# Loading x by halves of the partitions instead of halves of the columns

## The chip, the cores and the metric

The kernel runs on all 8 cores of one Trainium2 chip. Each core makes 2 of the 16 images of the output and gets, as its own input, the 10 images that those 2 depend on. The metric is the device time in microseconds (us) of the slowest core. The kernel before has a median of 341.54 us over 3 runs (341.32 to 342.00).

## The reference, cut to what matters

The input x is (16 images, 64 channels, 128, 128), float32. Two layers follow each other:

```
layer 0:  x_ht = dht_2d(x)                       # 2-D Hartley transform of each channel
          out_ht[:, :, :20, :20] = compl_mul2d(x_ht[:, :, :20, :20], w1)   # mixes the channels, mode by mode
          y = dht_2d(out_ht) / (128*128)
          y = gaussian smoothing of y along all four axes (9 taps, images and channels too)
          y = y * (|fftfreq| <= 0.25 along W)
layer 1:  out = prelu(bn1(conv3x3(bn0(y), w1)))
          out = prelu(bn2(conv3x3(out, w2)) + y)
```

Only 20 x 20 modes of each channel are needed, so all of x is read, and very little of it is kept: the smoothing along the images is folded into the first product.

## The kernel before, in words

The program is written engine by engine, with semaphores set by hand, in one block; each engine's order is the order of its code.

**The stage that reads x.** x lies in memory as 32 slices (`NX`), each of two channels: `x[n]` is 128 rows (the image rows, one for each partition) of 2,560 floats (10 images x 2 channels x 128), that is 10,240 bytes a row and 1,310,720 bytes a slice. `ring` is a buffer of `XR = 5` such slices. The SyncE queue (SP) issues every load of this stage, in one fixed order: two small tables (L338, L339), the 32 slices of x through `load(n)`, then `pcol`, `prow` and `f_sb` (L343, L344), five slices of `wmix` through the same `load(n)` into the same ring, and the remaining tables. Before, a slice goes in two transfers by columns, images 0 to 4 and images 5 to 9, each of 128 rows of 5,120 bytes (`X_PIECES`); the last slice of x goes in three (`LAST_PIECES`), so that its last part is small. From slice 5 on, SP waits ahead of each of the two transfers until the same half of the slice five before has been used (`x_lo_ready`, counted by L745).

Each half that lands has a semaphore of its own, `x_in[slot][h]`. `x_pieces(n)` (a generator that ScalarE, VectorE and TensorE all use) gives for each piece its columns, its running number and the semaphore that says it has landed. For each piece,

- ScalarE (ACT) waits for its landing (L491) and writes a rounded copy, `x_hi` (L492);
- VectorE (DVE) subtracts that from the original, `x_lo` (L745), and thereby frees the ring's half;
- TensorE (PE) multiplies `x_hi` by two tables (L993, 10 matmuls a piece) and later `x_lo` by one (L999), adding all 10 images into one PSUM bank.

A slice's result is copied out by ACT (L481), turned by PE (L973) and copied by DVE to `tbuf` (L735). These steps of slice n-1 stand among those of slice n.

**What follows.** When all 32 slices are in `tbuf`, PE makes the modes (L1013), mixes the channels with `wmix` out of the ring (L1030), and goes back to images (L1054, L1078). Then come the two convolutions in 18 steps, with PE, ACT, DVE and POOL passing parts to each other. The output is stored in 16 transfers of 512 KB from `store_rows` (L322), each of 64 partitions, that is one half of them: for image 0 SP issues lower half, upper half, four times, each pair when POOL has filled its rows; at the end SP issues the four lower halves of image 1 while ACT issues the four upper ones.

Of the kernel before, what the change touches and what calls it, by code (L numbers as in the profile page):

```python
# [12 lines left out]
CORES, IMAGES, C, N, K = 8, 16, 64, 128, 20  # L13
# [12 lines left out]
XC, XR, XS = 2, 5, 2  # L26
NX = C // XC
# [95 lines left out]
def conv_seq_kernel(nc, x, wmix, wconv, pcol, prow, fwd, f2tab, cblur, ytab, lift, rowfun, ident, out):  # L123
    with ExitStack() as ctx:
        def sem(name):
            return ctx.enter_context(nc.semaphore(name))

        def sb(name, shape, dt=F32, stack=ctx):
            return stack.enter_context(nc.sbuf_tensor(name, shape, dt))
# [39 lines left out]
        ring = sb("ring", [128, XR, XL], stack=first)  # L169
# [31 lines left out]
        x_lo_ready = sem("x_lo_ready")  # L201
        x_in = [[sem(f"x_in{s}_{h}") for h in range(XS)] for s in range(XR)]
# [73 lines left out]
        def x_pieces(n):  # L276


            for h, (i0, i1) in enumerate(LAST_PIECES if n == NX - 1 else X_PIECES):
                landed = (x_last_in, 16) if h == XS else (x_in[n % XR][h], 16 * (n // XR + 1))  # L280
                yield slice(i0 * XW, i1 * XW), XS * n + h + 1, landed
# [37 lines left out]
        def store_rows(engine, b, t, rows):  # L319

            dst = out[b][:, t * C + rows.start:t * C + rows.stop, :]
            engine.dma_start(dst.rearrange("c h w -> c (h w)"),  # L322
                             obuf[t * C:(t + 1) * C, b, rows].rearrange("p h w -> p (h w)")).then_inc(stored[b], 16)

        @block.sync
        def _(sp):
            def load(n):

                src = x[n] if n < NX else wmix[:, (n - NX) * XL:(n - NX + 1) * XL]
                for h, (i0, i1) in enumerate(LAST_PIECES if n == NX - 1 else X_PIECES):  # L330
                    part = slice(i0 * XW, i1 * XW)
                    if n >= XR and h < XS:

                        sp.wait_ge(x_lo_ready, XS * (n - XR) + h + 1 + (h > 0 and n - XR == NX - 1))
                    landed = x_last_in if h == XS else x_in[n % XR][h]
                    sp.dma_start(ring[:, n % XR, part], src[:, part]).then_inc(landed, 16)

            sp.dma_start(fwd_sb[:, :], fwd).then_inc(fwd_in, 16)  # L338
            sp.dma_start(ident_sb[:, :], ident).then_inc(ident_in, 16)  # L339
            for n in range(NX):  # L340
                load(n)
            for dst, src in ((pcol_sb[:, :], pcol), (prow_sb[:, :, :], prow)):
                sp.dma_start(dst, src).then_inc(norm_in, 16)  # L343
            sp.dma_start(f2_sb[:, :], f2tab).then_inc(f2_in, 16)  # L344
            for n in range(NX, NX + WCUT):
                load(n)
            for dst, src in ((w_f[:, :, :, :], wconv), (rowfun_sb[:, :, :], rowfun)):
                sp.dma_start(dst, src).then_inc(prep_in, 16)
            for dst, src in ((cblur_sb[:, :], cblur), (ytab_sb[:, :], ytab), (lift_sb[:, :], lift)):
                sp.dma_start(dst, src).then_inc(consts_in, 16)  # L350


            for part in range(FILL):
                sp.wait_ge(mid_ready, part + 1)
                rows = slice(part * C // FILL, (part + 1) * C // FILL)
                for t in range(2):
                    store_rows(sp, 0, t, rows)

            sp.wait_ge(last_mid_ready, FILL)
            sp.wait_ge(cols_out[0], G * B)  # L360
            for part in range(FILL):
                store_rows(sp, B - 1, 0, slice(part * C // FILL, (part + 1) * C // FILL))
            for b, count in enumerate((2 * FILL, 2 * FILL)):
                sp.wait_ge(stored[b], 16 * count)
# [110 lines left out]
        def _(act):  # L475
            def take_rows(n):

                act.wait_ge(x_used, n + 1)
                if n >= 2:
                    act.wait_ge(turned, n - 1)  # L480
                act.activation(rows_sb[:, n % 2], bank[0:BF, n % 2, 0:XW], ACT.Copy).then_inc(rows_ready, 1)  # L481
# [4 lines left out]
            for n in range(NX):  # L486
                if n >= 2:

                    act.wait_ge(x_used, n - 1)
                for part, _, landed in x_pieces(n):  # L490
                    act.wait_ge(*landed)  # L491
                    act.activation(x_hi[:, n % 2, part], ring[:, n % XR, part], ACT.Copy).then_inc(x_hi_ready, 1)  # L492
                if n > 0:
                    take_rows(n - 1)
# [13 lines left out]
            for k in range(KH // 2):  # L508

                act.wait_ge(mix_full, k + 1)  # L510
                for p in range(2):
                    rows = slice(p * C, (p + 1) * C)
                    src = flat[rows, 2 * k * MIX_ROW:(2 * k + 2) * MIX_ROW].rearrange("q (i n) -> q i n", i=2)
                    src = src[:, :, 0:KH * MG].rearrange("q i (j m) -> q i j m", m=MG)
# [845 lines left out]
```

## Time and profile before

| what | value |
|---|---|
| median of 3 runs | 341.54 us |
| the profiled execution | 339.72 us, its span 338.1 us on its slowest core (core 7) |
| spans of the 8 cores | 335.5 to 338.1 us |
| PE, PEld busy | 293.2 us (87%), 280.8 us (83%) |
| DVE, ACT, POOL busy | 240.9, 213.9, 112.0 us |
| read from HBM, written | 50.87 MB, 8.39 MB |
| TensorE's granted clock, mean | 0.966 to 0.972 |

The span is the time from the first instruction to the last on one core; the profiled execution's own time is 1.6 us longer than its longest span. A page of the profile gives the busy time of each engine, then the same in 40 slices of the span (here 8.45 us each): a digit is the busy share in tenths. The row PEclk is the granted clock of TensorE in tenths of full speed, DMA is the mean busy share of the core's 16 DMA engines, and GB/s is what they moved.

### The profile page before, as it was taken

The page shows a single profiled execution, that of the slowest core. Times are in us where ns is not written, and L with a number is a line of the kernel's source. Part 1 is how long each engine was busy: PE and PEld are TensorE (multiplying, and loading weights), DVE is VectorE, ACT ScalarE, POOL GpSimd, SP SyncE. Part 2 cuts the span into 40 slices and gives each one's busy share as a digit, 9 for nine tenths or more (in the row PEclk, how much of TensorE's full clock was granted, in tenths as well). Part 3 has the DMA queues.
Part 4 walks back from the last instruction along what each step waited for, and adds up shares of the span by engine and source line. Part 5 has one row for each costly group of instructions (what it writes and reads, how often), then busy time and mean ns, then how long its engine had stood idle before and what let it go on. Part 6 is the DMA issues. An engine that isn't in the chain of part 4 may idle for free.

```text
span 338.1 us, 6915 instructions; the slowest of 8 cores (335.5 to 338.1 us)
## 1 busy us (share of the span) xinstructions
PE 293.2 (87%) x2322; PEld 280.8 (83%) x2322; DVE 240.9 (71%) x350; ACT 213.9 (63%) x318; POOL 112.0 (33%) x124
## 2 busy tenths in 40 slices
PE   0799998999998999999997999999999999968500
PEld 0799988998998989899987898999999998958500
DVE  0578887887897888656475248998886887979600
ACT  2667766767767767111126469799998998857610
POOL 8000000000000000031883038466465469997500
PEclk9999999999999999999999799999999999997955
DMA  5999999999999999997000000000000026650078
GB/s 140 330 337 334 334 336 342 320 319 344 336 330 346 333 319 320 337 329 258 3 2 2 1 0 2 2 0 4 0 2 0 3 46 159 172 126 0 3 189 307
DMA packets 13546, 59.70 MB, mean 177 GB/s; under 512 B 1740, under 2 KB 2504, under 8 KB 12488
## 3 DMA queue, kind: packets, MB, share of 16 engines
q1 hardware_dynamic: 13192, 57.16, 52.4%
q10 hardware_dynamic: 320, 2.10, 1.8%
q8 instruction: 20, 0.33, 0.4%
q14 instruction: 14, 0.11, 0.1%
HBM read 50.87 MB, written 8.39 MB: 175 GB/s over the span
## 4 chain that ended last, share of the span: by engine, by line
PE 36%; DMA 33%; DVE 7%; POOL 7%; ACT 6%; issue 5%; SPq 0%; POOLq 0%; DVEq 0%; ACTq 0%
DMA ring<-in_x_dram 33%; PE bank L1162 8%; PE bank L1112 7%; PE bank L1030 7%; PE bank L1148 3%; PE bank L1013 3%; DVE x_lo L745 3%; ACT x_hi L492 3%; PE bank L1078 3%; PE bank L1187 2%; POOL v_f L384 2%; ACT obuf L602 1%; PE bank L1124 1%; POOL v_f L382 1%; POOL pq L392 1%
## 5 line engine op out<-in xcount | busy, mean ns | idle before, releaser
L745 DVE TENSOR_TENSOR x_lo<-ring,x_hi 128x1280 fp32r<-128x1280 f32 (+1 forms) x65 | 95.0, 1467 | 17.7 <-ACT x_hi L492 17.0
L492 ACT ACTIVATE x_hi<-ring 128x1280 fp32r<-128x1280 f32 (+1 forms) x65 | 81.7, 1259 | 39.8 <-DMA ring<-in_x_dram 39.3
L993 PE MATMUL bank<-x_hi,fwd_split 128*80 128x256 f32 x640 | 86.2, 285 | 15.4 <-ACT x_hi L492 15.2
L993 PEld LDWEIGHTS bank<-x_hi,fwd_split 128*80 128x80 f32 x640 | 77.5, 151 | 19.6 <-issue 19.5
L298 POOL TENSOR_TENSOR xx<-hbuf 64x40 f32<-64x40 f32 (+1 forms) x8 | 2.7, 337 | 141.2 <-ACT hbuf L502 138.3
L1162 PE MATMUL bank<-v_hi,w_hi 128*128 128x256 f32 x144 | 43.0, 298 | 6.3 <-DVE v_lo L857 3.4
L602 ACT ACTIVATE obuf<-y,coef 64x256 f32<-64x256 f32 (+2 forms) x59 | 41.3, 700 | 8.1 <-DVE y L885 7.6
L999 PE MATMUL bank<-x_lo,fwd_split 128*80 128x256 f32 x320 | 44.5, 285 | 0.0
L1162 PE MATMUL bank<-v_hi,w_lo 128*128 128x256 f32 x144 | 41.0, 285 | 0.0
L1162 PE MATMUL bank<-v_lo,w_hi 128*128 128x256 f32 x144 | 40.8, 284 | 0.0
L999 PEld LDWEIGHTS bank<-x_lo,fwd_split 128*80 128x80 f32 x320 | 37.6, 149 | 0.0
L1162 PEld LDWEIGHTS bank<-v_hi,w_hi 128*128 128x128 f32 x144 | 27.7, 193 | 7.6 <-issue 7.3
L382 POOL TENSOR_TENSOR v_f<-act_f 128x512 f32<-128x512 f32 x18 | 22.3, 1240 | 25.2 <-DVE act_f L842 25.2
L1162 PEld LDWEIGHTS bank<-v_lo,w_hi 128*128 128x128 f32 x144 | 27.9, 193 | 0.3
L392 POOL TENSOR_TENSOR pq<-m 128x256 f32<-128x256 f32 x18 | 19.0, 1055 | 27.1 <-ACT m L626 26.6
L1162 PEld LDWEIGHTS bank<-v_hi,w_lo 128*128 128x128 f32 x144 | 27.7, 192 | 0.0
L857 DVE TENSOR_TENSOR v_lo<-v_f,v_hi 128x1024 fp32r<-128x1024 f32 x18 | 26.0, 1443 | 1.4 <-ACT v_hi L615 1.0
L842 DVE SCALAR_TENSOR_TENSOR act_f<-neg,coef,bank 128x512 f32<-128x512 f32 x18 | 13.4, 743 | 15.4 <-ACT neg L596 15.3
L1030 PE MATMUL bank<-xx,ring 128*128 128x112 f32 x200 | 22.5, 275 | 0.0
L1030 PEld LDWEIGHTS bank<-xx,ring 128*128 128x128 f32 x200 | 22.4, 192 | 0.0
L735 DVE COPY tbuf<-bank 128x160 f32<-128x160 f32 x32 | 14.4, 449 | 10.0 <-PE bank L973 10.0
L615 ACT ACTIVATE v_hi<-v_f 128x1024 fp32r<-128x1024 f32 x18 | 19.0, 1057 | 2.2 <-PE bank L1187 1.6
(128 smaller groups left out, 505.6 us busy)
## 6 DMA issues: line engine op xcount, KB each, us to landing
ring<-in_x_dram SPq DMA_DIRECT2D x63, 640.0 KB, 16.8
ring<-in_wmix_dram SPq DMA_DIRECT2D x10, 640.0 KB, 19.0
out_dram<-obuf SPq DMA_DIRECT2D x12, 512.0 KB, 5.7
out_dram<-obuf ACTq DMA_DIRECT2D x4, 512.0 KB, 10.9
w_f<-in_wconv_dram SPq DMA_DIRECT2D x1, 768.0 KB
f_sb<-in_f2tab_dram SPq DMA_DIRECT2D x1, 487.0 KB, 17.3
ring<-in_x_dram SPq DMA_DIRECT2D x1, 384.0 KB, 15.9
prow_sb<-in_prow_dram SPq DMA_DIRECT2D x1, 320.0 KB, 16.5
```

Source lines behind the costliest of these rows:

```text
L382: pool.tensor_tensor(v[:, :, 0:4:3, :], a[:, :, 0:N].rearrange("p e (h s) -> p e s h", s=2), a[:, :, 2:2 + N].rearrange("p e (h s) -> p e ...
L392: pool.tensor_tensor(pq[:, :, 0], m12[:, :, 0], m12[:, :, 1], ALU.add)
L492: act.activation(x_hi[:, n % 2, part], ring[:, n % XR, part], ACT.Copy).then_inc(x_hi_ready, 1)
L602: last = act.activation(dst, src, ACT.Copy, scale=sign)
L615: last = act.activation(v_hi[:, at:at + 4], v_f[:, (G * b + j) % AR], ACT.Copy)
L745: dve.tensor_tensor(x_lo[:, n % 2, part], ring[:, n % XR, part], x_hi[:, n % 2, part].bitcast(F32), ALU.subtract).then_inc(x_lo_ready, 1)
L857: last = dve.tensor_tensor(v_lo[:, at:at + 4], v_f[:, n % AR], v_hi[:, at:at + 4].bitcast(F32), ALU.subtract)
L993: pe.matmul(full, fwd_split[:, t, i * NF:i * NF + BF], x_hi[:, n % 2, i * XW:(i + 1) * XW], start=i + t == 0, stop=False)
L999: last = pe.matmul(full, fwd_split[:, 0, i * NF:i * NF + BF], x_lo[:, n % 2, i * XW:(i + 1) * XW], start=False, stop=i == BI - 1)
L1030: last = pe.matmul(flat[:, at:at + MIX_WIDE], ring[:, n % XR, m * 128:(m + 1) * 128], xx[cut][:, x_at:x_at + MIX_WIDE], start=True, stop=True)
L1112: last = pe.matmul(bank[:, z_bank(b, n), 0:12 * NP], w[:, 2 * kh + t, :], v[:, 12 * k + t:12 * k + t + 12, :], start=m == 0, stop=m == len ...
L1162: last = pe.matmul(halves[m], w[:, 2 * m + t, :], v[:, at:at + 4, m, :], start=t == 0 and k == 0 and m == ms[0], stop=t == 1 and k == 2 an ...
```

## The change

Every slice of x but the last (31 of 32) is still loaded by two transfers of 655,360 bytes. The two are now cut by partitions: rows 0 to 63, and rows 64 to 127, each with its whole 10,240 bytes. They are issued behind each other on SP's queue and count on the same two semaphores as before. SP waits once for a slot, for the whole of the slice five before, and then issues both. ACT waits for both halves ahead of the first piece of a slice, and for none ahead of the second; the pieces that ACT, DVE and PE work on are still cut by columns. The last slice of x and the slices of `wmix` are loaded as before.

```
--- before.py
+++ after.py
@@ -327,6 +327,14 @@
             def load(n):
 
                 src = x[n] if n < NX else wmix[:, (n - NX) * XL:(n - NX + 1) * XL]
+                if n < NX - 1:
+
+                    if n >= XR:
+                        sp.wait_ge(x_lo_ready, XS * (n - XR) + XS)
+                    for h in range(XS):
+                        rows = slice(h * C, (h + 1) * C)
+                        sp.dma_start(ring[rows, n % XR, :], src[rows, :]).then_inc(x_in[n % XR][h], 16)
+                    return
                 for h, (i0, i1) in enumerate(LAST_PIECES if n == NX - 1 else X_PIECES):
                     part = slice(i0 * XW, i1 * XW)
                     if n >= XR and h < XS:
@@ -488,7 +496,11 @@
 
                     act.wait_ge(x_used, n - 1)
                 for part, _, landed in x_pieces(n):
-                    act.wait_ge(*landed)
+                    if n < NX - 1 and part.start == 0:
+                        for half in x_in[n % XR]:
+                            act.wait_ge(half, 16 * (n // XR + 1))
+                    elif n == NX - 1:
+                        act.wait_ge(*landed)
                     act.activation(x_hi[:, n % 2, part], ring[:, n % XR, part], ACT.Copy).then_inc(x_hi_ready, 1)
                 if n > 0:
                     take_rows(n - 1)
```

## Rows read from the trace of the kernel before

**Rows 1.** The page: busy share of PE and DMA, and GB/s, in 40 slices.

```profile
PE   0799998999998999999997999999999999968500
DMA  5999999999999999997000000000000026650078
GB/s 140 330 337 334 334 336 342 320 319 344 336 330 346 333 319 320 337 329 258 3 2 2 1 0 2 2 0 4 0 2 0 3 46 159 172 126 0 3 189 307
```

**Rows 2.** Chain of waits, in order of time: start us, us, what.

```profile
112.64 1.50 DVE x_lo L745
114.21 16.92 DMA ring<-in_x_dram
131.21 1.29 ACT x_hi L492
...
135.32 2.35 PE bank L993 x20
137.68 0.14 PE bank L973 x2
137.82 1.18 PE bank L999 x10
```

**Rows 3.** Stretches: length us, busy us of engines, PEclk, DMA share, GB/s.

```profile
20.00:130.00 110.00, 105.34 (x890) 101.60 (x889) 91.61 (x83) 77.78 (x84) 0.00 (x0) 1.00 0.99 333
290.00:300.00 10.00, 7.25 (x59) 6.90 (x58) 9.27 (x10) 8.08 (x13) 9.59 (x9) 1.00 0.86 206
300.00:322.00 22.00, 15.17 (x108) 14.50 (x106) 17.54 (x22) 14.09 (x23) 15.26 (x16) 0.92 0.01 4
```

**Rows 4.** DMA issues: xcount, KB each, median us from issue to landing.

```profile
ring<-in_x_dram SPq DMA_DIRECT2D x63, 640.0 KB, 16.8
```

**Rows 5.** Waits in total: engine, line, what it waited for, us, times, longest.

```profile
ACT x_hi L492 <- DMA ring<-in_x_dram: 39.3, 54, 2.8
```

**Rows 6.** By line: xcount, ns min/median/max, first and last start us.

```profile
L492 ACT ACTIVATE x_hi<-ring x65: 633/1277/1281, 9.0 to 135.4; 128x1280 fp32r<-128x1280 f32 x63, 128x768 fp32r<-128x768 f32 x1, 128x512 fp32r<-128x512 f32 x1
L481 ACT ACTIVATE rows_sb<-bank x32: 356/361/381, 16.6 to 139.1; 80x256 f32<-80x256 f32 x32
L745 DVE TENSOR_TENSOR x_lo<-ring,x_hi x65: 679/1492/1495, 10.4 to 136.8; 128x1280 fp32r<-128x1280 f32 x63, 128x768 fp32r<-128x768 f32 x1, 128x512 fp32r<-128x512 f32 x1
L735 DVE COPY tbuf<-bank x32: 437/448/459, 19.1 to 140.2; 128x160 f32<-128x160 f32 x32
L336 SPq DMA_DIRECT2D ring<-in_x_dram x65: 327/328/1735, 2.0 to 118.5; - x65
```

**Rows 7.** Stores of image 0 and moved GB/s in 40 slices of 276 to 301 us.

```profile
276.32 19.53 SPq L322 DMA_DIRECT2D out_dram<-obuf  x8
GB/s 0 0 210 210 210 210 197 315 236 105 13 0 0 210 210 210 210 197 315 223 105 0 170 223 223 210 118 328 288 131 0 170 223 210 210 79 354 315 144 0
```

**Rows 8.** Stretches around the four pairs of image 0 (columns as in rows 3).

```profile
277.50:280.00 2.50, 2.50 (x24) 2.50 (x23) 2.41 (x3) 2.35 (x5) 2.36 (x3) 1.00 1.02 203
277.50:282.40 4.90, 4.18 (x36) 4.01 (x35) 3.38 (x3) 4.72 (x8) 4.49 (x6) 1.00 0.90 214
284.20:289.20 5.00, 5.00 (x44) 5.00 (x43) 4.93 (x6) 4.64 (x8) 5.00 (x6) 1.00 0.87 210
290.00:294.90 4.90, 4.35 (x37) 4.19 (x36) 4.84 (x7) 4.04 (x7) 4.90 (x6) 1.00 0.89 216
295.70:300.60 4.90, 2.70 (x23) 2.52 (x22) 3.64 (x4) 3.59 (x5) 4.49 (x5) 1.00 0.89 217
```

**Rows 9.** The last stores, both halves at once from two queues; their issues.

```profile
322.48 5.84 SPq L322 DMA_DIRECT2D out_dram<-obuf  x4
322.54 5.86 ACTq L322 DMA_DIRECT2D out_dram<-obuf  x4
323.60:326.00 2.40, 0.00 (x0) 0.00 (x0) 0.00 (x0) 0.00 (x0) 0.00 (x0) 0.50 1.05 212
328.00:336.00 8.00, 0.00 (x0) 0.00 (x0) 0.00 (x0) 0.00 (x0) 0.00 (x0) 0.50 1.00 369
```

## The prediction, made before the changed kernel was run

> **What bounds the kernel now.** I read the page's row of 40 slices first. It shows two kernels behind each other: for about 18 slices the DMA engines are full at some 335 GB/s, and after that they are nearly idle while PE is full [rows 1]. The change touches only the first part, so the question is what sets the pace there. Next I read the chain of waits. There one piece repeats: a transfer of x of about 17 us, then one copy to x_hi, then one subtraction, then the next transfer, which that subtraction allowed [rows 2]. The 17 us are not the price of one transfer: 640 KB at 333 GB/s is 1.97 us. They are a queue: the ring holds five slices, and a new transfer stands behind the other ones in it, with a median of 16.8 us to its landing [rows 4]. The stretch from 20 to 130 us confirms it: the DMA engines are busy 0.99 of the time and move 333 GB/s [rows 3]. So a slice of 1,310,720 bytes takes 1.3107 MB / 333 GB/s = 3.94 us.
>
> Then I asked how far the engines are from that pace. PE needs for a slice 2.35 + 0.14 + 1.18 = 3.67 us [rows 2]. DVE needs 2 x 1.49 + 0.45 = 3.43 us and ACT 2 x 1.28 + 0.36 = 2.92 us [rows 6]. All are below 3.94 us, PE by only 7%. ACT's 54 waits for a landing, 39.3 us in all, say the same from the other side: data is late, not the engines [rows 5]. The stage is bound by the rate of the transfers, and all that follows it starts after its end.
>
> **The change part by part.**
>
> The bytes, the number of transfers and the queue are the same: 62 transfers of 640 KB (31 slices), 31 x 1.3107 = 40.63 MB, now 40.63 / 333 = 122.0 us. What is new is that one transfer reaches only half of the partitions. No load of this trace does so, but the stores do, each from 64 partitions (with 8,192 bytes a row). They are the nearest rows.
>
> One half alone: in the first 2.5 us of a pair of stores the DMA engines are all busy (share 1.02), and yet they move only 203 GB/s [rows 8]; the 40 slices of that stretch show a steady 210 [rows 7]. The start of the last stores, where the lower halves go alone, gives 212 at a share of 1.05 [rows 9]. So 64 partitions pass 203 to 212 GB/s, and the 16 DMA engines spend the rest of their busy time waiting. Both halves at once: when the lower halves from SP's queue and the upper ones from ACT's are under way together, the same engines at a share of 1.00 move 369 GB/s [rows 9]. The limit thus belongs to each half, not to the engines or the stores.
>
> The changed loads stand between these two. They come from one queue, lower, upper, lower, upper, so at each moment the DMA engines work on the same transfer or on neighbouring ones. The stores of image 0 have just this form, four pairs of lower and upper on SP's queue [rows 7]. A pair moves 214, 210, 216 and 217 GB/s, with the engines busy 0.90, 0.87, 0.89 and 0.89 of the stretch [rows 8]. Those idle edges are the start and the end of a lone pair; in a stream the next transfer is always queued [rows 4], and they go. So I divide: 214/0.90 = 238, 210/0.87 = 241, 216/0.89 = 243, 217/0.89 = 244, mean 241 GB/s. That is a little over one half's 210 because some engines run ahead into the next half: the slice after the first half shows 315 [rows 7]. I take 241 GB/s, since this row has the same order, queue and halves. The ends are 210 GB/s (all engines always on one half) and 333 GB/s (the halves overlap well enough that the present rate is back).
>
> Cost: 40.63 MB / 241 = 168.6 us against 122.0 us, **+46.6 us**. At the ends: 40.63 / 210 = 193.5, +71.5 us; and 0.
>
> Below nothing: can the rows of 10,240 bytes be a gain? No row shows a load of that form, so I bound it by what stands next: if the transfers were faster, PE would set the pace at 3.67 us a slice, 31 x (3.94 - 3.67) = -8.4 us at most. I take 0, since half the partitions at full engine share is already a loss in every row that has it.
>
> The Trainium skill, "SBUF — State Buffer", section "Door 1: The DMA port swizzle", has a rule on this. It says that partitions 0 to 63 reach 8 of the 16 ports and measured 196 GB/s at 1 MiB, and, under "Can I just issue two DMAs to hit both halves?", that two transfers of one half each gain only 6% together, since they serialize. For one half the trace agrees (203 to 212). For two at once it does not: 369 GB/s in the last stores. By the page the stream would be 196 x 1.06 = 208 GB/s, 40.63 / 208 = 195.3 us, +73 us; that is the first rival below, which has its own price from rows.
>
> The waits. SP now issues a slice's lower half only when the whole slice five before is used, one subtraction (1.49 us) later than before, and then two issues of 0.33 us [rows 6]. What is queued behind it is only further loads. The cover is the queue of about 17 us ahead of each new transfer [rows 4], so I cost it at 0; with that cover gone it would be 31 x 1.49 = 46 us. ACT now waits for both halves ahead of a slice's first piece. Behind ACT's wait stand its copies L492 and L481, and DVE and PE wait for these. Since both halves are then there, the second piece follows at once: 2.92 us of ACT, 3.43 of DVE and 3.67 of PE in a slice time of 1.3107 / 0.241 = 5.44 us. All fit, so 0. The last slice of x and wmix keep their form, so the chain from 131 us on [rows 2] moves as a whole and keeps its length. Late next is still the DMA.
>
> Sum against the profiled execution: 339.72 + 46.6 = 386.3 us. The median of the runs is 341.54, 0.5% above that execution; on it, 341.5 + 46.6 = 388 us.
>
> **The rivals.**
>
> *Lockstep.* All DMA engines stay on the same half, since each takes the transfers in the same order and the slower half holds all. For it: four slices of 210 in each pair [rows 7]. Against: the 315 behind them. Time: 341.5 + 71.5 = 413 us.
>
> *The halves fall out of step and the loss is gone (the other side).* Once some engines are a whole half ahead of others, both halves are always under way, as in the last stores with 369 GB/s [rows 9]. It decides from the point at which the stream passes 333 GB/s, the present rate: then the change costs nothing, or gains. For it: a queue of ten transfers gives room to drift, and a pair ends faster than it begins [rows 7]. Against: the 369 needed two queues, and an order that is fixed keeps engines that share a half together. Time 341.5 us, within 3 us to either side. A gain from the longer rows alone would also end here, down to 333 us.
>
> *PE loses its clock.* At 5.44 us a slice PE works 3.67/5.44 = 0.67 of the time. In the stretch of 300 to 322 us it worked 15.17/22 = 0.69, and the mean granted clock was 0.92 [rows 3], so some of it at 1.2 instead of 2.4 GHz. If the whole stage ran at the lower level, a slice would take 7.34 us of PE, which then is the bound: 31 x 7.34 = 227.5, +105.5 us, 447 us. Against: at 290 to 300 us PE worked 0.73 with a clock of 1.00, and a slower PE would be busy all the time.
>
> **How the numbers follow.** The partial overlap has a chance of 0.50; its own range is 225 to 290 GB/s, that is 180.6 to 140.1 us, times of 400 down to 360 us. Lockstep 0.24, out of step 0.16 (0.05 faster, 0.06 same, 0.05 slower), a gain from longer rows 0.05 (0.03 faster, 0.02 still slower), the clock 0.05. About 0.2% (0.7 us) is what a measurement of this kernel can tell from no change. So faster 0.08, same 0.06, slower 0.86. For the range I leave out the gains, most of the cases without loss, and the clock: 342 to 418 us.
>
> **What would show it.** In the stretch from 20 to 130 us: DMA share near 0.99 as now, and about 241 GB/s instead of 333, with a PE busy share near 0.67 and PEclk still 1.00. The median from issue to landing grows from 16.8 to some 5 x 5.44 - 4.3 = 23 us (five slices less a slice's 1.29 + 2 x 1.50 us from landing to release). ACT's wait for x grows by about the 47 us. The later stages keep their lengths. The prediction is wrong if the rate stays above 290 or falls to 210 GB/s with the share still full, or if the share falls: then SP's later issue, which I cost at 0, would be the cause.

## The result, and the profile after

The changed kernel takes 403.7 us (median of 6 runs) against 341.5 us for the kernel before in the same sessions: 1.178 times as long, 95% interval 1.173 to 1.182. In two of the six runs, and in one of two in experiment 4, cores of one die had a lower granted clock and took longer; the ratio is taken without them, and the median of the other four here is 402.3 us, 60.8 us more than before. The profiled execution has a span of 402.5 us on its slowest core, core 2. Lines of the changed kernel are numbered some 12 higher: L492, L745, L993, L999 are now L504, L757, L1005, L1011.

The page, with a slice of 10.06 us each (before: [rows 1]):

```profile
PE   0574976775887777695899997999999999977800
PEclk9998799899888898989899999999999999998965
DMA  6999999999999999999999000000000001771057
GB/s 146 213 222 215 214 223 215 216 221 214 222 217 222 217 221 218 224 220 222 339 323 328 5 2 2 1 2 2 0 3 2 0 2 28 178 177 40 2 137 280
```

Where the row of GB/s stood at some 335 it stands at 213 to 224, for 18 slices, and comes back to some 320 to 340 as soon as the last slice of x and wmix are loaded, which kept their form. The DMA engines are as full as before. PE now waits, and its granted clock drops again and again.

The same stretch as in [rows 3], one short one within it, and two around the end of the loads (length, busy us of PE, PEld, DVE, ACT, POOL, PEclk, DMA share, GB/s):

```profile
20.00:130.00 110.00, 79.77 (x579) 76.04 (x579) 59.74 (x55) 48.78 (x55) 0.00 (x0) 0.89 1.01 218
38.00:45.00 7.00, 5.75 (x28) 5.78 (x29) 3.34 (x3) 3.84 (x5) 0.00 (x0) 0.51 0.99 215
193.00:199.00 6.00, 4.06 (x24) 4.06 (x23) 2.90 (x2) 5.11 (x6) 0.00 (x0) 0.72 1.02 387
199.00:205.00 6.00, 5.91 (x51) 5.39 (x49) 3.69 (x5) 0.76 (x2) 0.00 (x0) 1.00 0.96 308
```

The chain of waits has the old form, a transfer of x, a copy, now two subtractions, the next transfer; but a transfer lands 24.6 us after its issue, not 16.9 [rows 2]. At its end one run of 20 matmuls takes 4.09 us, and the next 2.36:

```profile
166.83 1.50 DVE x_lo L757
...
168.89 24.58 DMA ring<-in_x_dram
...
193.56 1.28 ACT x_hi L504
...
194.97 4.09 PE bank L1005 x20
...
200.38 2.36 PE bank L1005 x20
...
202.88 1.19 PE bank L1011 x10
```

The median to landing [rows 4], ACT's waits [rows 5] and the copies' first and last start [rows 6]:

```profile
ring<-in_x_dram SPq DMA_DIRECT2D x63, 640.0 KB, 23.8
```

```profile
ACT x_hi L504 <- DMA ring<-in_x_dram: 107.1, 31, 6.7
```

```profile
L504 ACT ACTIVATE x_hi<-ring x65: 615/1261/1273, 12.4 to 198.1; 128x1280 fp32r<-128x1280 f32 x63, 128x768 fp32r<-128x768 f32 x1, 128x512 fp32r<-128x512 f32 x1
```

So the time went like this on the slowest cores of the two profiled executions. The last copy to x_hi starts at 198.1 us, not at 135.4: +62.7 us, in the loads. From there to the end of the last products with x_lo it is 204.07 - 198.1 = 6.0 us, before 139.00 - 135.4 = 3.6 us [rows 2, 6]: +2.4. The rest, 402.5 - 204.07 = 198.4, was 199.1 us: -0.7. Together 64.4 us, the difference of the two spans (402.5 - 338.1).

### The profile page after: what moved, and what is told of

The parts are those of the page before. It is cut to its first block, busy times and chain, and to the rows that moved or that the text cites. A ratio compares the mean times of both kernels' runs of the same rounds, so it can differ in the third digit from the quotient of the medians.

```text
span 402.5 us, 6889 instructions; the slowest of 8 cores (397.3 to 402.5 us)
## 1 busy us (share of the span) xinstructions
PE 309.2 (77%) x2322; PEld 295.1 (73%) x2322; DVE 240.9 (60%) x350; ACT 210.0 (52%) x318; POOL 112.0 (28%) x124
## 4 chain that ended last, share of the span: by engine, by line
DMA 40%; PE 31%; DVE 8%; POOL 6%; issue 5%; ACT 5%; SPq 1%; POOLq 0%; DVEq 0%; ACTq 0%
DMA ring<-in_x_dram 40%; PE bank L1174 7%; PE bank L1042 6%; PE bank L1124 5%; DVE x_lo L757 4%; PE bank L1160 3%; PE bank L1090 3%; PE bank L1025 2%; ACT x_hi L504 2%; PE bank L1199 2%; PE bank L1005 2%; POOL v_f L392 2%; ACT obuf L614 1%; PE bank L1136 1%; POOL v_f L390 1%
## 5 line engine op out<-in xcount | busy, mean ns | idle before, releaser
L1005 PE MATMUL bank<-x_hi,fwd_split 128*80 128x256 f32 x640 | 96.6, 314 | 62.8 <-ACT x_hi L504 62.8
L1005 PEld LDWEIGHTS bank<-x_hi,fwd_split 128*80 128x80 f32 x640 | 89.0, 172 | 69.2 <-issue 69.0
L757 DVE TENSOR_TENSOR x_lo<-ring,x_hi 128x1280 fp32r<-128x1280 f32 (+1 forms) x65 | 92.7, 1468 | 77.6 <-ACT x_hi L504 77.6
L504 ACT ACTIVATE x_hi<-ring 128x1280 fp32r<-128x1280 f32 (+1 forms) x65 | 78.0, 1247 | 107.1 <-DMA ring<-in_x_dram 107.1
L1011 PE MATMUL bank<-x_lo,fwd_split 128*80 128x256 f32 x320 | 46.8, 295 | 0.0
L1011 PEld LDWEIGHTS bank<-x_lo,fwd_split 128*80 128x80 f32 x320 | 40.1, 158 | 0.0
L400 POOL TENSOR_TENSOR pq<-m 128x256 f32<-128x256 f32 x18 | 17.8, 988 | 26.7 <-ACT m L638 26.2
## 6 DMA issues: line engine op xcount, KB each, us to landing
ring<-in_x_dram SPq DMA_DIRECT2D x63, 640.0 KB, 23.8
```

The costliest lines, as they stand in the source:

```text
L400: pool.tensor_tensor(pq[:, :, 0], m12[:, :, 0], m12[:, :, 1], ALU.add)
L757: dve.tensor_tensor(x_lo[:, n % 2, part], ring[:, n % XR, part], x_hi[:, n % 2, part].bitcast(F32), ALU.subtract).then_inc(x_lo_ready, 1)
L1005: pe.matmul(full, fwd_split[:, t, i * NF:i * NF + BF], x_hi[:, n % 2, i * XW:(i + 1) * XW], start=i + t == 0, stop=False)
L1011: last = pe.matmul(full, fwd_split[:, 0, i * NF:i * NF + BF], x_lo[:, n % 2, i * XW:(i + 1) * XW], start=False, stop=i == BI - 1)
```

## The experiments

Each is an edit of the changed kernel, shown as the lines that replace its two transfers unless said otherwise; where the number of transfers of a slice changes, the counts that are waited for change with it. GB/s and DMA share are those of the stretch from 20 to 130 us of the slowest core.

**1. The waits alone.**

```
-                    for h in range(XS):
-                        rows = slice(h * C, (h + 1) * C)
-                        sp.dma_start(ring[rows, n % XR, :], src[rows, :]).then_inc(x_in[n % XR][h], 16)
+                    for h, (i0, i1) in enumerate(X_PIECES):
+                        part = slice(i0 * XW, i1 * XW)
+                        sp.dma_start(ring[:, n % XR, part], src[:, part]).then_inc(x_in[n % XR][h], 16)
```

> The slices are cut by columns again (two transfers of 128 rows of 5,120 bytes), but SP still waits once for the whole slot and ACT still waits for both transfers ahead of the first piece. Theory (the halves of the partitions are the limit): 341.5 us within 1, and 333 GB/s in the stretch of 20 to 130 us, as before the change. Rival (the coarser waits cost the time): about 404 us, with a DMA share below 0.95.

Measured: 343.2 us, ratio 1.0048 (1.0010 to 1.0086), and the full rate:

```profile
20.00:130.00 110.00, 104.24 (x883) 100.95 (x882) 89.19 (x82) 73.33 (x82) 0.00 (x0) 1.00 0.99 334
```

The waits are not where the 61 us went. Here they are not free either: 0.5%, some 1.6 us. The chain of this kernel suggests a reason. From 128 us to the modes it holds no transfer any more, only PE, without a gap:

```profile
130.78 2.55 PE bank L1005 x20
133.34 0.14 PE bank L985 x2
133.48 1.19 PE bank L1011 x10
134.66 2.36 PE bank L1005 x20
137.02 0.14 PE bank L985 x2
137.16 1.19 PE bank L1011 x10
138.35 2.35 PE bank L1005 x20
```

PE has only 7% of slack in this stage. When each slice is given to it a piece later, it may fall behind the loads and have work left over at their end. This is a reading, not shown: the chains of experiments 2 and 10 also end with PE alone (from 128.8 and 113.7 us), and these two lose nothing.

**2. One transfer of 128 long rows.**

```
+                    sp.dma_start(ring[:, n % XR, :], src[:, :]).then_inc(x_in[n % XR][0], 16)
...
+                        act.wait_ge(x_in[n % XR][0], 16 * (n // XR + 1))
```

(The counts of the semaphore that x no longer uses are lowered where wmix waits on it.)

> Each slice but the last goes in one transfer of 128 rows of 10,240 bytes; waits as in the changed kernel. Theory (halves): the long rows cost nothing, 333 GB/s and 341.5 us within 2. Rival (rows of 10,240 bytes are slow in themselves): about 219 GB/s and 404 us.

Measured: 340.5 us, ratio 0.998 (0.9958 to 1.0002).

```profile
20.00:130.00 110.00, 104.63 (x894) 102.23 (x893) 89.77 (x83) 75.39 (x84) 0.00 (x0) 1.00 1.00 335
```

Rows of 10,240 bytes are not slow. With the whole height in one transfer, the rate is that of before. The waits are those of experiment 1, and here no loss is left of them.

**3. Halves with short rows.**

```
+                    for h in range(XS):
+                        rows = slice(h * C, (h + 1) * C)
+                        for i0, i1 in X_PIECES:
+                            part = slice(i0 * XW, i1 * XW)
+                            sp.dma_start(ring[rows, n % XR, part], src[rows, part]).then_inc(x_in[n % XR][h], 16)
```

> Halves of the partitions as in the changed kernel, but with rows of 5,120 bytes: four transfers a slice, two to the lower 64 partitions and then two to the upper. Theory (halves): as slow as the changed kernel, 219 GB/s (210 to 225) and 400 to 410 us. Rival (long rows): 333 GB/s and 341.5 us.

Measured: 401.9 us, ratio 1.178 (1.173 to 1.183).

```profile
20.00:130.00 110.00, 80.18 (x589) 76.21 (x589) 60.81 (x56) 49.72 (x56) 0.00 (x0) 0.91 1.03 220
```

The length of a row plays no part in the loss: with the old row length it is all there.

**4. Even and odd rows.** Each transfer still has 64 rows of 10,240 bytes, in the same queue, with the same waits; only which rows has changed.

```
-                        rows = slice(h * C, (h + 1) * C)
+                        rows = slice(h, 128, XS)
```

> As the changed kernel, but a slice's two transfers take the even and the odd rows, so each reaches partitions over the whole height, still 64 rows of 10,240 bytes. Theory A (the limit belongs to a half of the partitions, 0 to 63 or 64 to 127): both halves are in use at all times, 325 to 335 GB/s, 342 to 346 us. Theory B (the limit is in how 64 rows are dealt to the 16 DMA engines: two engines always write to the same few partitions): the rate stays at 215 to 240 GB/s and the time at 390 to 404 us.

Measured: 341.3 us, beside 341.0 for the kernel before (one run, so it has no interval).

```profile
20.00:130.00 110.00, 105.28 (x897) 102.53 (x896) 91.64 (x84) 74.75 (x84) 0.00 (x0) 1.00 1.00 337
```

This is the pair that settles it: 337 against 218 GB/s, by one line. A transfer of 64 rows is as fast as one of 128 when its rows lie over the whole height, and theory B's forecast of an unchanged rate fails. Its picture, engines that write to the same few partitions, is not excluded by this run: with other rows, the partitions that an engine writes to change as well. The Trainium skill, "SBUF — State Buffer", section "Door 1: The DMA port swizzle", agrees: by its map the rows 0 to 63 reach 8 of 16 ports, and the even rows all 16.

**5. The two halves in two queues.**

```
+                    sp.dma_start(ring[0:C, n % XR, :], src[0:C, :]).then_inc(x_in[n % XR][0], 16)
...
+            def load_upper(n):     # ACT: five ahead of its loop, then one a slice behind take_rows
+                if n >= XR:
+                    act.wait_ge(x_lo_ready, XS * (n - XR) + XS)
+                act.dma_start(ring[C:128, n % XR, :], x[n][C:128, :]).then_inc(x_in[n % XR][1], 16)
```

> As the changed kernel, but the upper halves are issued by ACT and the lower by SP, so that the two halves stand in two queues. Theory (one queue holds all DMA engines on the same half): both halves are under way together, the rate comes back to 320 to 340 GB/s and the time to 341 to 347 us. Rival (any transfer of 64 rows is slow, whatever runs beside it): 219 GB/s and 400 to 410 us.

Measured: 378.2 us, ratio 1.110 (1.103 to 1.117). The theory missed: two queues bring back 402.3 - 378.2 = 24.1 of the 60.8 us, not all.

```profile
20.00:60.00 40.00, 31.70 (x244) 30.39 (x243) 23.72 (x22) 20.89 (x23) 0.00 (x0) 0.96 1.01 243
60.00:100.00 40.00, 31.91 (x254) 30.26 (x252) 25.86 (x24) 19.70 (x23) 0.00 (x0) 0.96 1.02 251
100.00:140.00 40.00, 31.15 (x258) 29.23 (x256) 26.30 (x24) 22.17 (x25) 0.00 (x0) 1.00 1.01 265
140.00:160.00 20.00, 15.56 (x129) 14.70 (x130) 13.26 (x13) 11.71 (x14) 0.00 (x0) 1.00 1.01 273
```

It is not enough that both halves are queued at once. The rate rises through the stage, from 243 to 273 (from 160 us on, the last slice and wmix in their old form come in). Why it rises, and why the last stores, in the same form, reached 369 within a few us [rows 9] and these loads did not, stays open.

**6. The middle rows in one transfer.**

```
+                    for r0, r1, h in ((0, 32, 0), (32, 96, 1), (96, 128, 0)):
+                        sp.dma_start(ring[r0:r1, n % XR, :], src[r0:r1, :]).then_inc(x_in[n % XR][h], 16)
```

> A slice goes in three transfers with rows of 10,240 bytes: rows 0 to 31, rows 32 to 95, rows 96 to 127. Theory A: the middle one reaches both halves and runs at 333 GB/s (1.97 us), the two outer ones, 0.655 MB together, run at about 214 GB/s (3.06 us): 5.03 us a slice, 260 GB/s, 341.5 + 31 x (5.03 - 3.94) + 3 = 378 us. Rival (any transfer of 64 rows or fewer is slow): 219 GB/s or less and 404 us or more.

Measured: 390.2 us, ratio 1.145 (1.141 to 1.148), at 239 GB/s. Faster than the halves, as theory A wants, but by half of what it wants: 260 GB/s and 378 us were expected. With the outer rows at 214 GB/s, the middle ones would have run at 1.3107 / 0.239 - 3.06 = 2.42 us, 271 GB/s. That is the slowest core; the other seven move 244 to 255 GB/s, which by the same working gives the middle rows 283 to 315. What holds them below 333 the runs don't tell.

**7. Lower, upper, lower, upper, in shorter blocks.** As in 3, with the two loops exchanged.

```
+                    for i0, i1 in X_PIECES:
+                        part = slice(i0 * XW, i1 * XW)
+                        for h in range(XS):
+                            rows = slice(h * C, (h + 1) * C)
+                            sp.dma_start(ring[rows, n % XR, part], src[rows, part]).then_inc(x_in[n % XR][h], 16)
```

> Halves of the partitions with rows of 5,120 bytes, in the order lower, upper, lower, upper within a slice; the run with short rows had lower, lower, upper, upper. Theory (the engines stay on the same half, and only the change from one half to the other lets some run ahead; this lifts 210 to 219 GB/s): with twice as many changes the gain doubles. A block of 655,360 bytes takes 3.12 us at 210 and 2.99 at 219 GB/s, so a change gives 0.13 us, and a block of half the size takes 1.56 - 0.13 = 1.43 us, 229 GB/s: 177 us for x, 393 to 398 us in all. Rival (changes give nothing, the 219 has another cause): 219 GB/s and 401 to 404 us.

Measured: 389.7 us, ratio 1.144 (1.139 to 1.148). Twice as many changes of half do give more, and more than I had worked out. The cores disagree: spans from 351.4 to 383.7 us. Six of them move 241 to 260 GB/s in the same stretch, as core 2:

```profile
20.00:130.00 110.00, 81.27 (x651) 76.86 (x650) 66.66 (x61) 53.97 (x60) 0.00 (x0) 0.97 1.03 241
```

Core 5 of the same execution:

```profile
20.00:130.00 110.00, 98.80 (x820) 93.37 (x819) 84.29 (x78) 68.00 (x77) 0.00 (x0) 1.00 1.02 306
```

One program, the same transfers, 241 and 306 GB/s. Two of the eight cores (5 and 7, with spans of 351.4 and 354.2 us) are rid of most of the loss. So lower and upper blocks in one queue need not be slow; with these shorter blocks that happens on some cores, and the slowest core, which is the metric, is not among them. It is not a matter of which core: in another execution only core 2 had a much shorter span (358.9 us).

**8. PE kept busy.** Behind a slice's last products, for every slice but the last:

```
+                    for _ in range(8):
+                        pe.matmul(bank[0:BF, SPARE_BANK, 0:400], fwd_split[:, 0, 0:BF], fwd_split[:, 0, 0:400], start=True, stop=True)
```

> As the changed kernel, with 8 more matmuls of 400 columns into an unused bank behind each slice but the last, which keep PE busy while it waits for x. Theory: the granted clock in the stage goes from 0.89 to 1.00; the transfers stay the bound at 219 GB/s, so only the end of the stage gains, some 1 to 2 us of the time from the last landing to the first modes (8.4 us as a mean of the cores, 5.7 before the change): 401 to 403 us. Rival (the lower clock is a large part of the loss): 385 us or less.

Measured: 405.5 us, ratio 1.188 (1.185 to 1.191): nothing gained, and some 0.9% more than the changed kernel's 1.178. The clock is 1.00 in the whole stage, and the rate 222 GB/s:

```profile
20.00:130.00 110.00, 99.24 (x749) 89.32 (x748) 61.67 (x56) 49.65 (x56) 0.00 (x0) 1.00 1.02 222
```

Its chain at the end of the stage shows why the 1 to 2 us did not come:

```profile
193.47 2.56 PE bank L1005 x20
196.03 0.14 PE bank L985 x2
196.17 1.18 PE bank L1011 x10
197.35 1.45 PE bank L1015 x8
198.80 2.35 PE bank L1005 x20
```

The first 20 matmuls take 2.56 instead of 4.09 us, a gain of 1.5 us; the 8 added ones (L1015) stand in the path with 1.45. The lower clock is thus worth some 1.5 us at the end of the stage, and not a cause of the rest. Why the kernel comes out longer still is not shown.

**9 and 10. A version to use.** One transfer a slice, and the last slices by columns with a wait for each piece, as before the change: from slice 30 on (9) and from slice 28 on (10).

```
-                if n < NX - 1:
+                if n < NX - 2:       # 10: NX - 4; the same in ACT's loop
...
+                    sp.dma_start(ring[:, n % XR, :], src[:, :]).then_inc(x_in[n % XR][0], 16)
```

> One transfer of 128 rows of 10,240 bytes for the first 30 slices, as in the run with one transfer a slice, and slice 30 again by columns with a wait for each piece, as before the change. With one transfer the last landing came about 1 us earlier than before and the time from there to the first modes was 1.4 us longer (7.1 against 5.7 us). Theory (the longer time is the added wait at slice 30): both are had, 339 to 340.5 us, faster than before by 0.3 to 0.7%. Rival (the earlier landing was chance, or the wait is not the cause): 341 to 342 us.

> One transfer of 128 rows of 10,240 bytes for the first 28 slices, and the last four by columns with a wait for each piece, as before the change. With 30 slices in one transfer the last landing came about 1.3 us earlier than before the change, and the time from there to the first modes was 6.7 us against 5.7. Theory (the waits of the last few slices cost that 1 us): 5.7 us again, and 339 to 340.5 us. Rival: 340.5 to 341.5 us, no measurable gain over before.

Measured: 340.5 us, ratio 0.9977 (0.9955 to 0.9999), and 340.6 us against 341.3, ratio 0.9961 (0.9943 to 0.9980). The second is faster than the kernel before by 0.2 to 0.6%, little, but clear of no change. That its reason is the one I gave is not shown: the two intervals overlap, and on its slowest core the chain ends as in experiment 1, with PE alone. From the last copy's start (136.0 us) to the end of the last products with x_lo (140.15) it is 4.1 us there, before 3.6 [rows 2, 6].

## Why the prediction came out as it did

**The bound and the mechanism** held in outline. The stage follows the rate of the transfers, a transfer of one half of the rows has a lower rate at a full DMA share (1.01), and experiment 4 shows that it is the choice of rows alone: not their length (2, 3), not their number (4), not the waits (1). The choice of rows also decides from where in x a transfer reads, and no run changes only that. It is an unlikely cause: the rows of a store lie 64 KB apart in the output, and halves of stores show 203 to 212 GB/s too [rows 8, 9]; the middle rows of experiment 6 lie as close together in x as a half does, and are faster.

**The size of the main term was off.** The sum had 40.63 MB at 241 GB/s, +46.6 us; the stage ran at 219 (core 2, 20 to 180 us), 40.63 / 219 = 185.5 us, +63.5, and the loads of the profiled pair did take 62.7 us longer; the time rose by 60.8 us. The forecast's own bounds for the rate were 225 to 290 GB/s, and 219 lies below them. The time fell into 342 to 418 us only because that range took in lockstep; this was the width of the range, not the forecast. The step that failed is the division by the busy share, the one that ends with "So I divide". I took a lone pair of stores, found its second half faster than its first because some engines had run ahead, and counted on this gain in every half of a stream. It does not come again. In 12 us of the changed kernel's stream, cut in 40 slices, the row of GB/s repeats itself:

```profile
GB/s 273 68 341 171 171 307 102 410 137 205 273 68 341 171 171 307 102 410 137 205 273 68 341 191 171 273 102 410 137 205 273 68 341 205 171 307 68 410 137 239
```

The same ten numbers return every ten slices, that is every 3.0 us, and one transfer at 219 GB/s takes 0.6554 / 0.219 = 2.99 us. That fits engines that keep their places towards each other from one transfer to the next. The first four slices of each pair in [rows 7], 210 GB/s, were the better row for a stream; the undivided 210 to 217 of the pairs [rows 8] would have given +65 to +72 us. No run makes a stream of stores, so part of the difference may lie between stores and loads.

**Lockstep**, which had a chance of 0.24, comes nearer to the rate: 219 GB/s lie between its 210 and my 241, nearer to it. But its picture, all engines on the same half, is not what the trace shows. A transfer leaves 64 packets with its rows and 16 short ones. On core 3 the short ones of one transfer are spread over its 3.0 us, and so again for the next; 60 to 61, 61 to 62 and 62 to 63 us:

```profile
DMA packets 26, 0.19 MB, mean 195 GB/s; under 512 B 7, under 2 KB 7, under 8 KB 7
DMA packets 32, 0.27 MB, mean 266 GB/s; under 512 B 6, under 2 KB 6, under 8 KB 6
DMA packets 23, 0.20 MB, mean 205 GB/s; under 512 B 3, under 2 KB 3, under 8 KB 3
```

If each engine closes its part of a transfer with one of the 16, some engines are on one half while others are on the other for much of the time, and still this core moves 222 GB/s (20 to 130 us). In the packets' records almost every row is slow: on all 8 cores 98 of 100 rows between 20 and 130 us take 0.63 to 0.82 us, while the median with even and odd rows is 0.385 us. So engines that are ahead get no faster rows from it, against the reason that I gave for 241, and a limit of a whole half, as I had it, does not describe this. A limit among a few engines that write to the same partitions would; the packets do not name their engine, so the cause at this level stays open. The estimate from the Trainium skill ("SBUF — State Buffer", section "Door 1: The DMA port swizzle"), 208 GB/s, was nearer as well. Its word that two such transfers "serialize" is too strong by these runs, since core 5 in experiment 7 had 306 GB/s from one queue; the measurement decides.

**Out of step**, the rival on the other side, did not happen: the loss stayed on every core of the profiled execution (spans 397.3 to 402.5 us). That most of the loss can go without another choice of rows is shown by cores 5 and 7 in experiment 7, and in part by the rise in 5; that the engines' order is the reason there is not shown.

**The waits** were costed at 0. In the changed kernel the rate hides them, since SP's later issue leaves the DMA share full. Beside loads by columns they cost 1.6 us (experiment 1), with one transfer a slice nothing that shows (experiment 2). The chain of experiment 1 points to a way I had not named, though it is not shown: ACT waits for both halves, PE gets each slice later, and PE's slack of 7% is too small to catch up. I had named the cover of the transfers (the queue) and not looked for PE's.

**PE's clock.** I expected 1.00 in the stage; it was 0.89. As the bound of the stage this rival is wrong: PE still waits for x (107.1 us of ACT's waits stand ahead of it), and with the clock held at 1.00 the time does not fall (experiment 8). But that the chain from 131 us on "moves as a whole and keeps its length" missed by 2.4 us on the slowest core. Of these 4.09 - 2.36 = 1.7 us stand in one line of the chain, 20 matmuls at a granted clock of 0.72 in the mean.

**What was to be seen.** The median to landing was to be 23 us; it is 23.8. This is luck: at 219 GB/s a slice takes 5.99 us, and the same formula gives 5 x 5.99 - 4.3 = 25.6 us. PE's busy share was to be 0.67; it is 79.77/110 = 0.73. At the rate that was measured 3.67/5.99 = 0.61 was to be expected, so PE took longer over its work, the slower clock being one reason. ACT's wait was to grow by about 47 us; it grew by 67.8 (39.3 to 107.1), most of it by the slower loads; the new waits alone bring it to 43.5 us (experiment 1).

## What to carry to other kernels

Cut a load by columns, or not at all, but not into the lower and the upper 64 partitions: each of these halves passes some 210 to 220 GB/s here, the whole height 335, at the same busy share of the DMA engines, so the share does not show the loss (a slow row keeps its engine busy) and GB/s does. If a load must have 64 rows, spread them over the whole height. When a rate is taken from a short burst, don't count what its first and last moments give: a stream repeats its steady middle.

## What the runs showed of the hardware that I had not expected

- A stream of transfers can stay at the lower rate for 180 us: 213 to 224 GB/s in each of 18 slices of the page, with a pattern that repeats every 3.0 us where I looked (100 to 112 us).
- Two queues with one half each do not run like the whole height: 251 GB/s (20 to 130 us) against 337 for even and odd rows in one queue.
- With the same transfers in one queue, the rate can differ between cores of one execution by a quarter (241 and 306 GB/s in experiment 7, 20 to 130 us).
- In the changed kernel almost every row took about twice as long as with even and odd rows (0.63 to 0.82 against a median of 0.385 us), though the engines were not all at the same place of the stream.
- PE's granted clock fell to its lower level, 1.2 GHz (a mean of 0.51 from 38 to 45 us), in a stage in which PE was busy 0.73 of the time (mean 0.89), and stayed at 2.4 GHz when 8 short matmuls a slice were added (busy 0.90, mean 1.00). In experiment 7 it was 1.00 on core 4 as well, where PE was busy 78.09/110 = 0.71.
